# Cross-attention units of TensorE in pairs, and the value product one matmul per head in four column groups

## The chip, the core and the metric

The kernel runs on one core of a Trainium2 chip. The metric is the device time of one launch in microseconds, the median of the runs, lower is better. The engines are TensorE (PE, with its weight loads PEld), VectorE (DVE), ScalarE (ACT), GpSimd (POOL) and SyncE (SP), each with an instruction queue of its own; the DMA transfers are issued from SP and from ACT.

## The reference

Eight batches of 64 queries and 1601 context rows, width 256. A layer norm and a residual stand around each of three layers; the change lies in the first, a cross-attention with 16 heads of width 16:

```python
Qp = Q @ Wq + bq
Kp = K @ Wk + bk
Vp = Kp @ Wv + bv                       # the values are projected from the keys
Qh, Kh, Vh = (a.reshape(B, -1, 16, 16).transpose(0, 2, 1, 3) for a in (Qp, Kp, Vp))
scores = jnp.einsum('bhqd,bhkd->bhqk', Qh, Kh) / math.sqrt(16)
attn = jax.nn.softmax(scores, axis=-1)
Oh = Qh + jnp.einsum('bhqk,bhkd->bhqd', attn, Vh)
```

Behind it come layer norms, one output projection with a GELU, a causal self-attention and a top-1 mixture of eight feed-forward experts, all over the 512 query rows. They are the tail of the kernel.

## The kernel before

**Tiles and units.** The 1601 keys of a batch are 13 tiles (KT = 13: twelve of 128 and one of 65 with a padded last column), in NC = 4 chunks of up to 512. The 16 heads are two groups of 8 (g = 0 and 1). TensorE's work on a batch is cut into units, which an order written out as a list names by a letter and a number:

- **t** (8 units): transposes of the context, two halves of the width for each chunk (L1268).
- **k** (8 units): the key projection, for one group of heads and one chunk; 6 matmuls of 512 columns, three products of split operands for each half of the width (L1286). k 0 to 3 are group 0, k 4 to 7 group 1. The last chunk of each has 66 columns.
- **v** (13 units): the value projection of a key tile, for each half of the width a 512-column and a 256-column matmul (L1299, L1302).
- **b** (26 units, 13 a group): scores in bfloat16 from which only the maximum of each row is taken, with the queries as the stationary side. A full unit is two 512-column matmuls, one for each head of a pair, which write partitions 0 to 63 and 64 to 127 of a bank; the 13th has eight 65-column matmuls for the last key tile (L1324). VectorE reduces each unit to one column of maxima (L1487, L1490).
- **p** is VectorE's: five small steps that make of the maxima of a group the three bfloat16 parts of the negative row maximum (L1499 to L1508). **m** transposes them on TensorE (L1337), and ScalarE copies them into `qst` (L1183), the queries with the maximum as further rows of the contraction.
- **s** (26 units): the exact scores minus the maximum, keys on the partitions, 8 matmuls of 64 columns (L1353). ScalarE takes the exponential of the 128x512 result into `prob` (L1193).
- **a** (26 units): the value product. A unit has 4 matmuls, one for each pair of heads and key tile: 34 weights (two heads of 16 values and a one, whose column gives the sum of the softmax) by 128 columns (two heads of 64 queries), to partitions 0 to 33 or 64 to 97 of `bkO`, by the parity of the pair (L1369). The operands are f32, and each is two records in the trace. Half of what is computed, the values of one head by the probabilities of the other, is not used.
- **o**: ScalarE copies `bkO` to `osb` in two copies of 34x512 (L1208), TensorE transposes it in four blocks of 128 (L1383), and VectorE divides by the sums (L1515 to L1521).

**The order.** There is no scheduler: each engine walks the same list and waits on semaphores. A batch is `between_batches() + value_order() + score_order(0, True)`. `between_batches` has the t and k units of this batch with the s and a units of group 1 of the batch before mixed in: EARLY = 3 of these are spread up to the fourth k unit, and the rest stands in equal shares ahead of the other four k units. `value_order` has the v units; between them stand the b units of group 0, two behind each of v1 to v6 and the last behind v7, then p after v9 and m after v10. `score_order(0, True)` goes s, b, a: one score unit, one maximum unit of group 1 and one product two units behind, and at its end m of group 1. After the last batch, `TAIL_ORDER` holds the s and a units of its group 1 with parts of the tail's chain at the places that CHAIN_EARLY names.

**Banks.** The b units go through two PSUM banks in turn (`bkX`, 3 and 4), so b number n waits on TensorE until VectorE has reduced number n - 2. The s units have `bkS` (5 and 6), and `bkO` is bank 7 for all of a batch's products.

**The keys' way.** `stack_keys` needs the projected keys of each head in three bfloat16 parts as rows of `kst`. VectorE and POOL make the parts `kp` (L1474, L1481, L1104), the SP queue writes them to DRAM as `k_parts` (L1040, `write_keys`) and loads them again in the stacked layout, 12 loads of 200 KB for a group of heads, called a train here (L1049, `stack_keys`); the first six loads serve the first four heads of the group. On the SP queue the writes and the train of group 0 stand ahead of the writes and the train of group 1. The b unit 0 of a group waits for the first half of the train, its unit 6 (the seventh) for the second half.

## Time and profile before

| | |
|---|---|
| Time, median of 3 runs | 666.01 us (665.71 to 667.83) |
| The profiled execution's own time | 662.42 us |
| Its span | 660.3 us |
| Mean granted clock of TensorE | 0.937 |
| TensorE busy | 581.6 us, 88% of the span |
| VectorE, ScalarE, GpSimd busy | 51%, 46%, 27% |
| Moved by DMA | 103.77 MB, mean 157 GB/s |

The profiled execution is one execution of the same program; its own time is 2.1 us above its span and 3.6 us below the median. A batch takes 57.9 us in it (the m units of group 1 of the batches 2 to 8 follow each other at that distance), and the batches together fill the span up to about 510 us; the rest is the tail. A granted clock of 1.00 is TensorE's 2.4 GHz, 0.50 is 1.2 GHz. In rows of groups of matmuls, the time of a row runs to the modelled end of its last matmul; where the next row starts before that end, the distance of the two starts is what the unit takes. An arrow in brackets gives the idle time ahead of a row and what ended it.

### The profile page before, as it was taken

To read this page: it belongs to the slowest core of one execution; us is meant where nothing else is said; L and a number is where in the kernel's file an instruction comes from. 1 tells how busy PE (TensorE), PEld (TensorE's weight loads), DVE (VectorE), ACT (ScalarE), POOL (GpSimd) and SP (SyncE) were. 2 spreads that over 40 slices of the span, in tenths; PEclk is the share of its full clock that TensorE was granted. 3 is DMA by queue.
4 is the path that set the end of the run, shared out by engine and by line. 5 is a ranking of instruction groups with operands and counts; after the bars stand their busy time and mean duration, and the time that the engine had idled before them with its cause. 6 is when DMAs were issued, how large, how long until landed. Compare 5 with 4: busy or idle time off the path is not lost.

```text
span 660.3 us, 15335 instructions
## 1 busy us (share of the span) xinstructions
PE 581.6 (88%) x5429; PEld 402.7 (61%) x5429; DVE 339.3 (51%) x736; ACT 302.8 (46%) x578; POOL 175.9 (27%) x241
## 2 busy tenths in 40 slices
PE   3867999999999999999999999999998455499997
PEld 2654667567666766766676676667666324256665
DVE  3645663665565376556636655663661656322221
ACT  2412665555565555556555555655555121022222
POOL 2224322502332250233225023313540100400111
PEclk9966999999999999999999999999999575589999
DMA  9688637815863781586378158607820910268882
GB/s 226 137 238 220 136 109 201 216 29 191 210 145 99 199 211 37 187 213 147 99 197 220 31 183 214 149 0 198 214 52 1 267 53 0 77 226 288 293 294 80
DMA packets 67446, 103.77 MB, mean 157 GB/s; under 512 B 7616, under 2 KB 46257, under 8 KB 67424
## 3 DMA queue, kind: packets, MB, share of 16 engines
q1 hardware_dynamic: 53312, 88.79, 50.5%
q10 hardware_dynamic: 13296, 13.12, 6.7%
q0 software_dynamic: 816, 1.58, 0.7%
q8 instruction: 13, 0.21, 0.1%
q14 instruction: 9, 0.07, 0.0%
HBM read 77.86 MB, written 25.59 MB: 157 GB/s over the span
## 4 chain that ended last, share of the span: by engine, by line
PE 70%; DVE 10%; DMA 6%; issue 5%; ACT 3%; SPq 2%; POOL 2%; DVEq 0%; POOLq 0%; ACTq 0%
PE bank L1369 15%; PE bank L1324 9%; PE bank L1286 9%; PE bank L1353 9%; PE bank L1299 8%; PE bank L723 5%; PE bank L742 4%; PE bank L1302 3%; PE bank L1268 2%; DMA kst<-k_parts 2%; DVE cxT_part L1463 2%; DMA x_sb<-in_x 1%; DVE mx L1487 1%; POOL kp L1104 1%; DVE res L1474 1%
## 5 line engine op out<-in xcount | busy, mean ns | idle before, releaser
L1487 DVE TENSOR_REDUCE mx<-bank 128x1 f32<-128x512 f32 x192 | 126.6, 688 | 65.7 <-PE bank L1324 65.2
L1193 ACT ACTIVATE prob<-bank 128x512 f32<-128x512 f32 (+1 forms) x208 | 123.2, 594 | 61.8 <-PE bank L1353 61.1
L1369 PE MATMUL bank<-prob,vaug 128*34 128x128 f32 (+1 forms) x1664 | 123.3, 275 | 0.0
L1104 POOL TENSOR_TENSOR kp<-res,kp 128x512 bf16<-128x512 f32 x64 | 59.3, 926 | 177.1 <-DVE kp L1481 175.9
L1286 PE MATMUL bank<-cxT_part,wk_part 128*128 128x512 f32 (+1 forms) x384 | 93.9, 383 | 2.9 <-DVE res L1474 2.9
L1202 ACT ACTIVATE res<-bank 128x512 f32<-128x512 f32 (+1 forms) x104 | 61.2, 597 | 71.6 <-PE bank L1302 54.6
L1369 PEld LDWEIGHTS bank<-prob,vaug 128*34 128x34 f32 (+1 forms) x1664 | 84.8, 111 | 11.7 <-issue 0.7
L1353 PEld LDWEIGHTS bank<-qst,kst 99*128 99x128 bf16 (+1 forms) x1664 | 61.0, 100 | 47.4 <-issue 30.4
L1120 POOL TENSOR_TENSOR vaug<-res 128x256 f32<-128x256 f32 (+1 forms) x104 | 75.3, 734 | 54.2 <-ACT res L1202 54.2
L1299 PE MATMUL bank<-wkv_parts,cxT_part 128*128 128x512 f32 (+1 forms) x208 | 87.5, 445 | 2.0 <-DVE qtok L1543 2.0
L1474 DVE SCALAR_TENSOR_TENSOR res<-bank,bkc,kp 128x512 f32<-128x512 f32 x64 | 40.5, 633 | 92.1 <-ACT kp L1178 92.1
L1353 PE MATMUL bank<-qst,kst 99*128 (+2 forms) x1664 | 85.2, 195 | 1.1 <-ACT qst L1183 0.7
L1324 PE MATMUL bank<-kst,qb 96*64 96x512 bf16 (+1 forms) x512 | 76.9, 354 | 6.0 <-DMA kst<-k_parts 3.7
L1286 PEld LDWEIGHTS bank<-cxT_part,wk_part 128*128 128x128 f32 x384 | 63.8, 193 | 18.1 <-issue 5.5
L1178 ACT ACTIVATE kp<-bank,bkc 128x512 bf16<-128x512 f32 x64 | 38.1, 597 | 59.7 <-PE bank L1286 59.5
L1302 PE MATMUL bank<-wkv_parts,cxT_part 128*128 128x256 f32 (+1 forms) x208 | 59.2, 285 | 0.0
L1299 PEld LDWEIGHTS bank<-wkv_parts,cxT_part 128*128 128x128 f32 (+1 forms) x208 | 39.0, 188 | 27.0 <-issue 11.5
L1268 PE MATMUL bank<-ident,cx 128*128 128x128 f32 (+1 forms) x208 | 34.9, 293 | 21.4 <-DVE cxT_part L1463 12.0
L1463 DVE TENSOR_TENSOR cxT_part<-bank,cxT_part 128x512 fp32r<-128x512 f32 (+1 forms) x64 | 35.0, 571 | 24.6 <-ACT cxT_part L1167 24.3
L1324 PEld LDWEIGHTS bank<-kst,qb 96*64 96x64 bf16 x512 | 23.0, 108 | 32.6 <-DVE mx L1487 14.6
L1268 PEld LDWEIGHTS bank<-ident,cx 128*128 128x128 f32 (+1 forms) x208 | 24.0, 147 | 29.9 <-DVE cxT_part L1463 13.8
L625 ACT ACTIVATE hT<-bank,b1c 128x128 f32<-128x128 f32 x72 | 19.5, 382 | 47.8 <-PE bank L732 47.8
(183 smaller groups left out, 530.8 us busy)
## 6 DMA issues: line engine op xcount, KB each, us to landing
kst<-k_parts SPq DMA_DIRECT2D x192, 200.1 KB, 5.2
w_sb<-in_L_ffn_W SPq DMA_DIRECT2D x18, 1024.0 KB, 5.9
cx<-in_ctx ACTq DMA_DIRECT2D x24, 512.0 KB, 4.4
k_parts<-kp SPq DMA_DIRECT2D x48, 256.0 KB, 4.6
k_parts<-kp SPq DMA_DIRECT2D x48, 144.2 KB, 4.2
qst<-q_parts SPq DMA_DIRECT2D x6, 256.0 KB, 4.9
a_slots<-empty SPq DMA_DIRECT2D x1, 1419.0 KB, 12.3
x_slots<-empty SPq DMA_DIRECT2D x1, 1408.0 KB, 6.2
```

The costliest lines, as they stand in the source:

```text
L1104: pool.tensor_tensor(kp[2][:, g, c * CH * P:c * CH * P + w], res[:, k % RR, 0:w], kp[1][:, g, c * CH * P:c * CH * P + w], ALU.subtract).th ...
L1120: pool.tensor_tensor(vaug[0:r, t, :, 0:DH], res[0:r, t % RR, 0:D].rearrange("p (h d) -> p h d", d=DH), res[0:r, t % RR, D:2 * D].rearrange ...
L1193: act.activation(prob[0:rows_, n % RP, :], bkS[n % 2][0:rows_, :], ACT.Exp).then_inc(s_exp, 1)
L1202: act.activation(res[0:keys(n), n % RR, :], bkV[n % 2][0:keys(n), :], ACT.Copy).then_inc(s_vcp, 1)
L1268: mm = pe.transpose(bkT[n % 2][:, (t % CH) * P:(t % CH) * P + keys(t)], cx[0:keys(t), t, kt * P:(kt + 1) * P], ident[0:keys(t), 0:keys(t)])
L1286: mm = pe.matmul(bkK[n % 3][:, 0:w], wk2[wp][:, k, g * P:(g + 1) * P], cxT[xp][:, k, c * CH * P:c * CH * P + w], start=(k == 0 and wp == x ...
L1299: pe.matmul(bkV[n % 2][0:keys(n), :], cxT[0][:, k, at], wkv2[:, k, :, :].rearrange("p a n -> p (a n)"), start=(k == 0), stop=False, skip_g ...
L1302: mm = pe.matmul(bkV[n % 2][0:keys(n), 0:D], cxT[1][:, k, at], wkv2[:, k, 0, :], start=False, stop=(k == KD - 1), skip_group_check=True)
L1324: mm = pe.matmul(bkX[n % 2][64 * e:64 * e + SQ, at:at + w], qb[:, h, :], kst[0:QR, h, key:key + w], start=True, stop=True)
L1353: mm = pe.matmul(bkS[n % 2][0:keys(t), at:at + SQ], kst[0:KR, h, t * P:t * P + keys(t)], qst[0:KR, h, bass.ds(b * SQ, SQ)], start=True, st ...
L1369: mm = pe.matmul(bkO[r:r + 2 * VW, (jj // 2) * P:(jj // 2 + 1) * P], vaug[0:keys(t), t, 2 * jj:2 * jj + 2, :].rearrange("p h v -> p (h v)" ...
L1487: dve.tensor_reduce(mx[:, g * NPJ + j, c:c + 1], bkX[n % 2][:, :], AX.X, ALU.max).then_inc(s_mx, 1)
```

## The change

**The product.** A unit of products has one matmul per head and key tile: 17 weights (16 values and the one) by 64 columns, 8 matmuls and 16 records a unit instead of 4 and 8. Head h writes partitions 32 * (h % 4) and up, so the heads of four successive numbers lie in four groups of 32 columns of the array. All 26 products of a batch fill 256 columns of `bkO` instead of 512. VectorE clears `bkO` once at the start (semaphore `s_oz`); `osb` loses its own memset on POOL. There is one copy of 128x256 from `bkO` to `osb`, two transposes instead of four, and VectorE's last steps read the new layout with as many instructions as before.

**The order.** `score_order` goes in pairs: two s, two b, two products of the pair before (three b units in the first round, so that the b units run one ahead); p of group 1 stands behind the last b. `value_order` places the b units of group 0 as 4, 3, 3, 3 behind v3, v5, v7 and v9, p after v9, and m after v11 instead of v10. `between_batches` has EARLY = 4 instead of 3, then four s or a units ahead of each k unit. The chain's parts in the tail order move by one place where they stood on even places.

**Banks.** The b units of group 0 have four banks (3, 4, 5 and 6, the s banks being free there), those of group 1 three (3, 4 and 2, the value bank being free there), so they wait for the maximum four or three units back; the third unit of group 1 also waits for the last value tile's copy. A k unit after the first three waits for all maxima of the batch before, by a constant.

```diff
-        bkX = [bank[3], bank[4]]
+        def bkX(n):
+            return [bank[3], bank[4], bank[5], bank[6]][n % 4] if n < UG else [bank[3], bank[4], bank[2]][(n - UG) % 3]
...
-        osb = ab("osb", [P, H // 4 * P])
+        osb = ab("osb", [P, H // 4 * SQ])
...
-        CHAIN_EARLY = {1: "a0", 4: "a1", 6: "a2", 8: "a3"}
+        CHAIN_EARLY = {1: "a0", 5: "a1", 7: "a2", 9: "a3"}
...
             order, w = [("v", 0), ("o", 0)], 0
             for t in range(1, KT):
                 order.append(("v", t))
-                while w < min(UG, (UG * t + KT - 7) // (KT - 6)):
-                    order.append(("b", w))
-                    w += 1
+                if t % 2 and t >= 3:
+                    while w < min(UG, 4 + (t - 3) // 2 * 3):
+                        order.append(("b", w))
+                        w += 1
                 if t == KT - 4:
                     order.append(("p", 0))
-                if t == KT - 3:
+                if t == KT - 2:
                     order.append(("m", 0))
...
             order, w = [], 0
-            for n in range(UG + 2):
-                if n < UG:
-                    order.append(("s", g * UG + n))
-                while beside and w < min(UG, n + 2):
+            for n in range(0, UG + 2, 2):
+                order += [("s", g * UG + m) for m in range(n, min(UG, n + 2))]
+                while beside and w < min(UG, n + 3):
                     order.append(("b", UG + w))
                     w += 1
-                if beside and n == UG - 2:
-                    order.append(("p", 1))
-                if n >= 2:
-                    order.append(("a", g * UG + n - 2))
+                    if w == UG:
+                        order.append(("p", 1))
+                order += [("a", g * UG + m) for m in range(max(0, n - 2), min(UG, n))]
             return order + ([("m", 1)] if beside else [])
-        EARLY = 3
+        EARLY = 4
...
+                elif unit_ != ("k", NKP - 1):
+                    at = EARLY + 4 * (n - early)
+                    order += scores[at:at + 4]
                 else:
-                    rest, left = scores[EARLY:], len(keys_) - early
-                    order += rest[(n - early) * len(rest) // left:(n - early + 1) * len(rest) // left]
+                    order += scores[EARLY + 4 * (n - early):]
...
-                    pool.memset(osb[:, :], 0.0).then_inc(s_ones, 1)
...
-                        for half in range(2):
-                            r = 64 * half
-                            act.activation(osb[r:r + 2 * VW, :], bkO[r:r + 2 * VW, :], ACT.Copy
-                                           ).then_inc(s_ocp, 1)
+                        act.activation(osb[:, :], bkO[:, 0:H // 4 * SQ], ACT.Copy).then_inc(s_ocp, 1)
...
-                            pe.wait_ge(s_mx, i * UB - 1 + n)
+                            pe.wait_ge(s_mx, i * UB)
...
-                        if n >= 2:
-                            pe.wait_ge(s_mx, i * UB + n - 1)
-                        else:
+                        if n >= UG:
+                            pe.wait_ge(s_mx, i * UB + max(UG, n - 2))
+                            if u == 2:
+                                pe.wait_ge(s_vcp, i * NV + NV)
+                        elif n >= 4:
+                            pe.wait_ge(s_mx, i * UB + n - 3)
+                        elif n < 2:
                             pe.wait_ge(s_res, i * NKP + NKP - 1 + n)
...
                         for j, t, place in unit(u):
-                            jj = g * NPJ + j
-                            r = 64 * (jj % 2)
-                            mm = pe.matmul(bkO[r:r + 2 * VW, (jj // 2) * P:(jj // 2 + 1) * P],
-                                           vaug[0:keys(t), t, 2 * jj:2 * jj + 2, :].rearrange("p h v -> p (h v)"),
-                                           prob[0:keys(t), n % RP, place * P:(place + 1) * P],
-                                           start=(t == 0 and jj < 2), stop=(t == KT - 1),
-                                           skip_group_check=True)
+                            for e in range(2):
+                                h = g * HG + 2 * j + e
+                                r = 32 * (h % 4)
+                                mm = pe.matmul(bkO[r:r + VW, (h // 4) * SQ:(h // 4 + 1) * SQ], vaug[0:keys(t), t, h, :],
+                                               prob[0:keys(t), n % RP, place * P + e * SQ:place * P + (e + 1) * SQ],
+                                               start=(t == 0 and h < 4), stop=(t == KT - 1), skip_group_check=True)
...
-                        for blk in range(H // 4):
+                        for blk in range(H // 8):
...
+            dve.memset(bkO[:, :], 0.0).then_inc(s_oz, 1)
```

The three pieces below are the instructions in TensorE's own queue in the order of the program (the line, the operation, output and inputs, tile, and how many in a row). REGISTER_ALU rows compute a semaphore's count ahead of a wait. The lines of the kernel after stand some 2 to 10 higher.

TensorE **between two batches**, at the key projections of group 1 (L1286 before, L1288 after), with s units (L1353, L1359) and products (L1369, L1378) of group 1 of the batch before. Before:

```order
L1278 REGISTER_ALU
L1286 MATMUL bank<-cxT_part,wk_part 128x512 x6
L1348 REGISTER_ALU
L1353 MATMUL bank<-qst,kst 128x64 x8
L1369 MATMUL bank<-prob,vaug 34x128 x4
L1348 REGISTER_ALU
L1353 MATMUL bank<-qst,kst 128x64 x8
L1369 MATMUL bank<-prob,vaug 34x128 x4
```

After:

```order
L1280 REGISTER_ALU
L1288 MATMUL bank<-cxT_part,wk_part 128x512 x6
L1378 MATMUL bank<-prob,vaug 17x64 x16
L1354 REGISTER_ALU
L1359 MATMUL bank<-qst,kst 128x64 x8
L1354 REGISTER_ALU
L1359 MATMUL bank<-qst,kst 128x64 x8
L1280 REGISTER_ALU
L1288 MATMUL bank<-cxT_part,wk_part 128x512 x6
```

Single s and a units in turn have become two units of products (16 matmuls) and then two of scores.

TensorE **in the value stage**: b units of group 0 (L1324, L1330) among the value tiles (four matmuls each, L1299 and L1302, or L1301 and L1304). Before:

```order
L1313 REGISTER_ALU
L1324 MATMUL bank<-kst,qb 64x512 x2
L1313 REGISTER_ALU
L1324 MATMUL bank<-kst,qb 64x512 x2
L1292 REGISTER_ALU
L1299 MATMUL bank<-wkv_parts,cxT_part 128x512
L1302 MATMUL bank<-wkv_parts,cxT_part 128x256
L1299 MATMUL bank<-wkv_parts,cxT_part 128x512
L1302 MATMUL bank<-wkv_parts,cxT_part 128x256
```

After:

```order
L1319 REGISTER_ALU
L1330 MATMUL bank<-kst,qb 64x512 x2
L1319 REGISTER_ALU
L1330 MATMUL bank<-kst,qb 64x512 x2
L1319 REGISTER_ALU
L1330 MATMUL bank<-kst,qb 64x512 x2
L1294 REGISTER_ALU
L1301 MATMUL bank<-wkv_parts,cxT_part 128x512
L1304 MATMUL bank<-wkv_parts,cxT_part 128x256
L1301 MATMUL bank<-wkv_parts,cxT_part 128x512
L1304 MATMUL bank<-wkv_parts,cxT_part 128x256
```

Three b units stand in a row where there were two; these are the ones behind v7. Two value tiles follow until the last three, behind v9, where before every tile up to v7 had its own.

TensorE **in the score stage**, s, b of group 1 and a. Before:

```order
L1353 MATMUL bank<-qst,kst 128x64 x8
L1313 REGISTER_ALU
L1324 MATMUL bank<-kst,qb 64x512 x2
L1362 REGISTER_ALU
L1369 MATMUL bank<-prob,vaug 34x128 x4
L1353 MATMUL bank<-qst,kst 128x64 x8
L1313 REGISTER_ALU
L1324 MATMUL bank<-kst,qb 64x512 x2
L1369 MATMUL bank<-prob,vaug 34x128 x4
```

After:

```order
L1359 MATMUL bank<-qst,kst 128x64 x16
L1315 REGISTER_ALU
L1330 MATMUL bank<-kst,qb 64x512 x2
L1315 REGISTER_ALU
L1330 MATMUL bank<-kst,qb 64x512 x2
L1378 MATMUL bank<-prob,vaug 17x64 x16
L1359 MATMUL bank<-qst,kst 128x64 x16
L1315 REGISTER_ALU
```

One step of the order now holds two units of each kind.

## Rows read from the trace of the kernel before

**Rows 1.** The page: busy us of each engine, share of the span, instructions.

```profile
PE 581.6 (88%) x5429; PEld 402.7 (61%) x5429; DVE 339.3 (51%) x736; ACT 302.8 (46%) x578; POOL 175.9 (27%) x241
```

**Rows 2.** Stretches: length; busy us PE, PEld, DVE, ACT, POOL; clock, DMA share, GB/s.

```profile
48.00:51.00 3.00, 1.01 (x5) 0.58 (x4) 2.25 (x4) 0.00 (x0) 0.19 (x1) 0.99 1.07 226
51.00:54.00 3.00, 2.19 (x8) 1.49 (x6) 0.60 (x1) 0.63 (x2) 2.33 (x3) 0.50 1.05 234
...
61.00:511.00 450.00, 434.56 (x4864) 303.03 (x4862) 254.63 (x493) 256.03 (x455) 138.25 (x192) 1.00 0.56 144
```

**Rows 3.** Time line of the SP queue, one batch: start us, us, what.

```profile
278.34 7.59 SPq L1049 DMA_DIRECT2D kst<-k_parts  x12
...
295.63 7.58 SPq L1049 DMA_DIRECT2D kst<-k_parts  x12
```

**Rows 4.** Stretches as in rows 2: the first key train and the writes behind it.

```profile
278.50:294.00 15.50, 15.45 (x161) 10.83 (x157) 6.43 (x15) 8.21 (x15) 5.74 (x7) 1.00 0.96 231
```

**Rows 5.** Issues in 285.2:285.7, 298.8:299.4, 302.3:303: count, KB, us to landing.

```profile
kst<-k_parts SPq DMA_DIRECT2D x2, 200.1 KB, 6.5
...
kst<-k_parts SPq DMA_DIRECT2D x1, 200.1 KB, 4.8
...
kst<-k_parts SPq DMA_DIRECT2D x2, 200.1 KB, 6.1
```

**Rows 6.** TensorE time line: b and m units of batches 5 and 2.

```profile
295.03 0.41 PE L1324 MATMUL bank<-kst,qb 96*64 96x512 bf16 x2
...
309.82 0.41 PE L1324 MATMUL bank<-kst,qb 96*64 96x512 bf16 x2
...
319.01 0.39 PE L1337 MATMUL bank<-identb,mpt 128*3 128x128 bf16 x4
...
130.97 0.63 PE L1324 MATMUL bank<-kst,qb 96*64 96x512 bf16 x4 [0.81 <-DMA kst<-k_parts]
```

**Rows 7.** TensorE's time line, the rhythm s b a, and the 65-column b unit.

```profile
258.60 0.32 PE L1324 MATMUL bank<-kst,qb 96*64 96x65 bf16 x8
258.75 0.61 PE L1369 MATMUL bank<-prob,vaug 128*34 128x128 f32 x8
...
306.13 0.41 PE L1353 MATMUL bank<-qst,kst 99*128 x8
306.47 0.41 PE L1324 MATMUL bank<-kst,qb 96*64 96x512 bf16 x2
306.71 0.61 PE L1369 MATMUL bank<-prob,vaug 128*34 128x128 f32 x8
307.25 0.41 PE L1353 MATMUL bank<-qst,kst 99*128 x8
```

**Rows 8.** TensorE's time line between two batches: two k units and the first v.

```profile
271.82 0.39 PE L1286 MATMUL bank<-cxT_part,wk_part 128*128 128x66 f32 x2
...
274.95 1.68 PE L1286 MATMUL bank<-cxT_part,wk_part 128*128 128x512 f32 x6
...
288.35 0.48 PE L1299 MATMUL bank<-wkv_parts,cxT_part 128*128 128x512 f32 x1
```

**Rows 9.** TensorE's time line after the loop: m, then two s units.

```profile
492.73 0.39 PE L1337 MATMUL bank<-identb,mpt 128*3 128x128 bf16 x4
...
493.79 0.64 PE L1353 MATMUL bank<-qst,kst 99*128 99x64 bf16 x16 [0.68 <-ACT qst L1183]
```

**Rows 10.** Time line of VectorE: maxima, and the first and last of the small steps.

```profile
305.05 2.56 DVE L1487 TENSOR_REDUCE mx<-bank 128x1 f32<-128x512 f32 x4 [2.72 <-PE bank L1324]
...
316.87 0.43 DVE L1490 TENSOR_REDUCE mx<-bank 128x4 f32<-128x260 f32 x1 [0.33 <-PE bank L1324]
...
318.51 0.17 DVE L1508 TENSOR_TENSOR mpt<-nr,mpt 128x4 bf16<-128x4 f32 x1
```

**Rows 11.** Time line where the last batch's products end.

```profile
509.18 1.21 ACT L1208 ACTIVATE osb<-bank 34x512 f32<-34x512 f32 x2 [0.86 <-PE bank L1369]
...
510.44 0.66 PE L1383 MATMUL bank<-ident,osb 128*128 128x128 f32 x4 [1.31 <-ACT osb L1208]
```

More of the change, by code:

```diff
@@ L186, in perceiver_kernel @@
         mpt = ab("mpt", [P, NPJ, 4], BF16)
-        rec = ab("rec", [P, H // 4, 2])
+        rec = ab("rec", [P, H // 8, 4])
         attn.close()
@@ L284, in perceiver_kernel @@
         s_ocp = sem("s_ocp")
+        s_oz = sem("s_oz")
         s_otr = sem("s_otr")
@@ L1323, in body @@
                                 h = g * HG + 2 * j + e
-                                mm = pe.matmul(bkX[n % 2][64 * e:64 * e + SQ, at:at + w],
+                                mm = pe.matmul(bkX(n)[64 * e:64 * e + SQ, at:at + w],
                                                qb[:, h, :],
@@ L1362, in body @@
                             pe.wait_ge(s_vev, i * NV + NV)
-                            if not first:
-                                pe.wait_ge(s_ocp, 2 * i)
+                            if first:
+                                pe.wait_ge(s_oz, 1)
+                            else:
+                                pe.wait_ge(s_ocp, i)
                         pe.wait_ge(s_exp, b * UB + n + 1)
                         for j, t, place in unit(u):
-                            jj = g * NPJ + j
-                            r = 64 * (jj % 2)
-                            mm = pe.matmul(bkO[r:r + 2 * VW, (jj // 2) * P:(jj // 2 + 1) * P],
-                                           vaug[0:keys(t), t, 2 * jj:2 * jj + 2, :].rearrange("p h v -> p (h v)"),
-                                           prob[0:keys(t), n % RP, place * P:(place + 1) * P],
-                                           start=(t == 0 and jj < 2), stop=(t == KT - 1),
-                                           skip_group_check=True)
+                            for e in range(2):
[4 more added lines that the diff above has]
+                                               start=(t == 0 and h < 4), stop=(t == KT - 1), skip_group_check=True)
                         mm.then_inc(s_pv, 1)
                     elif kind == "o" and not first:
-                        pe.wait_ge(s_ocp, 2 * i)
+                        pe.wait_ge(s_ocp, i)
                         if order is not TAIL_ORDER:
```

23 lines of the change are left out of this document (12 added, 11 removed).

## The prediction

> **What bounds the kernel now.** The page comes first: TensorE is busy for 581.6 us, 88% of the span, the next engine for 51% [rows 1]. From 61 to 511 us the loop over batches keeps it busy 434.56 of 450 us at the full clock [rows 2]; no other engine gets near. So TensorE seems to be the bound. One more question decides this case: what would be late next? I take one batch apart, the one whose last row-maximum transpose (unit m of group 1) stands at 319.01 us [rows 6].
>
> The SP queue shows two trains of key loads in it: 12 issues from 278.34 and 12 from 295.63 us [rows 3]. The transfers run without a hole from the first train until the key writes are through (DMA share 0.96 from 278.5 to 294) [rows 4], the second train waits for the key writes between them, and its last two issues land 6.1 us (median) after they go out, so the last at about 302.6 + 6.1 = 308.7 us [rows 5]. The b unit that needs it, the seventh of group 1, starts at 309.82 us [rows 6]: **1.1 us of slack**. In the second batch the first b unit of group 1 even waits 0.81 us for the loads [rows 6]. So the chain of key loads takes nearly as long as TensorE's own work.
>
> **The value product.** A unit issues 8 matmul records (4 products, two records each for f32) of 128 columns and 34 weights. From its start to the next unit it takes 0.54 us, 306.71 to 307.25 [rows 7]. Two column groups already run at once: the two 512-column matmuls of a b unit, one per group, need 0.24 us from 306.47 to 306.71 [rows 7], where a projection matmul of 512 columns alone has 0.25 us (six in 1.68 us with some 0.17 us of modelled end) [rows 8]. Sixteen s matmuls in a row take 0.64 us, again with 0.17 of end, so 0.235 us a unit [rows 9]; the same unit before a b takes 0.34 [rows 7]. The 0.10 us between is the price of going from whole-width to 64-wide matmuls; so an a unit is 0.44 us of products and 0.10 of such a switch. After the change a unit has 16 records of 64 columns, in four groups. Each group streams two products of 64 columns where it had two of 128, so half: 0.22 us. Bounds: 0.44 (no more than two at once) and 0.22; nearest row for short matmuls in groups is the 65-column b unit, 8 weight loads and matmuls in 0.15 us, 19 ns each [rows 7]; 16 of them would be 0.30. I take 0.23.
>
> The Trainium skill, TensorE: Matmul & The Clock Gate, Part 1, says start-to-start never drops below about 25 ns however small the matmul is. The 19 ns of the 65-column unit disagree; by the page a unit would be 0.40 us. The mechanism is a rival below.
>
> **Switches.** In the score stage the order is s b a, two switches of 0.10 us a unit (b to a stays 64 wide: 306.47 to 306.71 holds no gap). In pairs it is s s b b a a with three in two units if going from 64 wide to 32 wide costs one as well. No row has such a step; bounds 0 and 0.10, I take 0.10. The Trainium skill, TensorEngine Tiling (Array Packing), Key Properties, says a change of tiling mode drains the engine, whatever the modes; the trace agrees for the ones it has. Two units cost now 2 x 1.115 = 2.23 us (306.13 to 307.25 is one) [rows 7]; then 0.47 + 0.48 + 0.46 + 3 x 0.10 = **1.71 us**. VectorE needs 2 x 0.66 us for the two maxima (four in 2.56) [rows 10], ScalarE 2 x 0.60 by the size of its copies [rows 11]: hidden.
>
> **Between the batches** the stretch from the end of the fourth k unit, which starts at 271.82, to the first value tile at 288.35 [rows 8] takes some 15.8 us. Thirteen products by 0.21 are 2.7 us; changes between whole-width and narrow matmuls fall from 22 to 12, 1.0 us; one s unit has moved ahead, 0.2: 3.9 us saved per batch. **None of it arrives.** The loads do not move: their trains follow from the fourth k unit, which keeps its place. TensorE then waits. Walking forward from 284.4 us: v0 to v3, four b units, v4, v5, two b units, then the seventh b waits for the second half of train one (last issue 285.3 + 6.5 [rows 5] = 291.9) until 292.0, where it ran at 295.03 before [rows 6]: 3.0 of the 3.9 us are left. From here b units stand in threes, the last three after v9. VectorE has three maxima (1.3 + 0.43) and the five small steps (1.81 us with the last maximum, 316.87 to 318.68 [rows 10]) behind them and delivers at 300.2; the m unit, now after v11, stands ready at 298.5 and waits 1.7 us. After v12, s, s the first b of group 1 is ready at 301.9 and waits until 303.7 for the first half of train two (its sixth issue, at 299, lands 4.8 us on [rows 5]). Its seventh b would be ready at 307.0 and waits until 308.7 + 0.1 = **308.8** instead of 309.82.
>
> **The sum.** (1) The seventh b of group 1 moves to the landing: 1.0 us here, nothing in a batch that waits already, such as the second [rows 6]; 0.5 on average, 8 x 0.5 = 4.0 us. (2) From there to the m unit: before 309.82 to 319.01 [rows 6], 9.2 us. After: b 0.24, switch 0.10, a a 0.46, two rounds of 1.71, then s s, b and the short b 1.06, last b done at 5.3; VectorE is one maximum behind (5.95 + 0.05), then its last maximum and the five steps, 1.81, so m at 7.8 us. TensorE alone would be done at about 7.0: **VectorE binds** these last microseconds. 8 x 1.4 = 11.2 us. (3) At the start of each batch four s units now stand among the transposes, exponentials between ScalarE's copies: 7 x 0.2 = 1.4 us lost; bounds 0 and 0.5 each. (4) After the loop no loads are waited for: from m at 492.73 to the output transposes at 510.44 it is 17.7 us [rows 9, 11]. Thirteen s and a units, three changes for two units instead of four, and ScalarE's 13 x 0.60 as the next bound, with the two blocks of the chain (3.5 us) inside: 13.2 to the last product; then one copy of 128x256, about 0.4 us by half of a 128x512, for two of 0.60 (1.21) [rows 11]. 13.9 for 17.7, 3.8 us. The cleared bank at the start sits where VectorE waits for the first weights; without the osb memset ScalarE starts earlier, while TensorE has yet to wait for the first keys: nothing. Total 4.0 + 11.2 - 1.4 + 3.8 = 17.6 us. The profiled execution is 662.4 us by its own time, 644.8 after; the median of the runs lies 3.6 above it, so **648 us**.
>
> **Rivals.** *The clock falls.* The grant fell to 0.50 (1.2 GHz) at 51 us, after a stretch with 1.01 of 3.00 us busy; in the full loop, 97% busy, it never did [rows 2]. My walk leaves TensorE idle 1.7 us before m, 1.8 before the first b of group 1 and 1.8 before the seventh: between 298.5 and 303.7 it works 1.6 us. That lies between the cases seen. If it falls in each batch, some 2.4 us of remaining work run at half speed, less what the waits swallow: 1.2 us a batch, 8 x 1.2 = 9.6, 658 us. Chance 0.25. The Trainium skill, TensorE: Matmul & The Clock Gate, Part 1, holds that idle gaps bring the clock down; the trace agrees at 51 us, with the numbers above.
>
> *No more than two at once.* If the four groups don't overlap, or matmuls start no faster than s units show (0.235 / 8 = 29 ns [rows 9], 16 x 29 = 0.47 us a unit), the a unit gains nothing. Then the stretch of (2) is 9.4 us, (4) 1.2 instead of 3.8, and 4.0 - 1.6 - 1.4 + 1.2 = 2.2: 664 us. Against it: the pairs of b and the 65-column unit. Chance 0.12.
>
> *Slower: instructions.* The change doubles weight loads and matmuls of the product, 1664 to 3328. If the engine can't fetch a load and a matmul in less than the 62 ns that the s b a rhythm shows on average (18 in 1.115 us [rows 7]), a unit costs 16 x 0.062 = 0.99 us, 0.55 more in each of 208 units, 114 us, less about 0.1 of switches in each, 21: 759 us (the key trains give no cover, they follow the fourth k unit). It decides from some 34 ns, where 16 of them cost the 0.10 more than 0.44 that the switches give. Against it: sixteen s matmuls in 0.64 us. Chance 0.05.
>
> *More than that.* If the loads land earlier since TensorE releases VectorE and POOL earlier, (1) grows; the transfers without a hole speak against it. 1 us a batch, 640 us. Chance 0.06.
>
> **How the numbers follow.** Likeliest, 0.52: 648 us, own range 643 to 653 ((1), (3) and (4) with their bounds). With the clock case up to 660 and the early side to 641, 0.83 is held. Of the no-overlap case half falls on either side of 664.0, the 0.3% that a measurement here can tell from no change. Faster 0.89, same 0.05, slower 0.06.
>
> **What would show it.** Right: product units 0.23 us; rounds of 1.7 us; TensorE idle in front of L1330 of some 4 to 5 us a batch, released by DMA kst<-k_parts, and 1.7 in front of the m unit (L1343), released by VectorE; each batch some 2 us shorter; key trains at the same distance from the fourth k unit. Wrong: granted clock under 1.00 inside the loop; product units of 0.4 us or more; the second train landing at another distance from the fourth k unit (36.9 us before, 271.82 to 308.7 [rows 5, 8]).

## The result: 4.4% slower, and the profile after

| | before | after |
|---|---|---|
| Median | 666.92 us (665.71 to 668.93, 4 runs) | 696.24 us (695.10 to 697.27, 4 runs) |
| Ratio, 95% interval | | 1.0443 (1.0407 to 1.0478) |
| Span of the profiled execution | 660.3 us | 693.0 us |
| Mean granted clock of TensorE | 0.937 | 0.867 |

Here and below, a median is over all executions of a kernel, and a ratio leaves out those that took over 1.5% more than its fastest.

The forecast was 648 us, in a range of 641 to 660. The kernel became 29 us slower where 18 us of gain were expected, though each unit took at the full clock what the prediction said of it.

The page of the kernel after, first part (busy us, share of the span, instructions), answers to [rows 1]; the two lines under it are its slices of the granted clock and the row of the queue that carries instructions.

```profile
PE 560.7 (81%) x7077; PEld 392.5 (57%) x7077; DVE 333.8 (48%) x737; ACT 291.7 (42%) x570; POOL 174.9 (25%) x240
...
PEclk9968899889978987897799789979998756579999
...
q8 instruction: 71, 1.16, 0.7%
```

TensorE has less to do and waits more. In the page of before the clock row shows 9 without a break from the fifth slice to the thirty-first, and the instruction row reads 13 packets and 0.21 MB. Those 58 further packets are the one line of the page that nothing in the prediction answers to.

Where the time went is seen from one turn of the loop. TensorE's time line of the kernel after, around the place where one turn ends and the next begins (start us, us, what, and in brackets the idle time ahead and what ended it):

```profile
335.50 1.17 PE L1378 MATMUL bank<-prob,vaug 128*17 128x64 f32 x48
336.72 0.39 PE L1343 MATMUL bank<-identb,mpt 128*3 128x128 bf16 x4
340.70 1.46 PE L1270 MATMUL bank<-ident,cx 128*128 128x128 f32 x8 [3.59 <-issue]
342.85 1.97 PE L1270 MATMUL bank<-ident,cx 128*128 128x128 f32 x8 [0.69 <-DVE cxT_part L1471]
```

Before, the first transposes of the next batch stood 0.32 us behind m:

```profile
319.01 0.39 PE L1337 MATMUL bank<-identb,mpt 128*3 128x128 bf16 x4
319.33 0.66 PE L1268 MATMUL bank<-ident,cx 128*128 128x128 f32 x4
```

Now there are 4.0 us, and the release is "issue": no engine and no transfer that the profile shows was waited for. What fills the pause is the branch that ends the loop's body. The time line leaves branches out, but the rows of the loop's own line have them: how many, shortest, median and longest in ns, and the first and last start in us, before and then after:

```profile
L999 PEldq COMPARE_BRANCH  x7: 76/208/235, 145.2 to 492.4; - x7
L1005 PEldq COMPARE_BRANCH  x7: 83/3410/3874, 143.8 to 529.6; - x7
```

The branch back to the head of the loop, taken six times (the seventh leaves the loop and is the shortest), took 0.21 to 0.23 us before and takes 3.30 to 3.87 us now. There are six such places (eight batches; the first is outside the loop and seven are turns of it); at them m and the transposes are 3.7 to 4.2 us apart, 3.4 to 3.9 more than before.

Stretches of the same batch: length, busy us of TensorE, granted clock, DMA share, GB/s.

```profile
336.80:340.50 3.70, 0.31 (x4) 1.00 0.02 4
341.60:348.30 6.70, 6.01 (x29) 0.52 0.46 149
...
321.00:331.00 10.00, 9.26 (x135) 0.50 0.57 118
```

The clock falls to 1.2 GHz twice in a batch: behind the pause at the turn, and once more at 321 us, behind the waits that the prediction did foresee. Those waits, in the same time line:

```profile
318.67 0.38 PE L1343 MATMUL bank<-identb,mpt 128*3 128x128 bf16 x4 [1.72 <-DVE mpt L1516]
...
322.10 1.49 PE L1330 MATMUL bank<-kst,qb 96*64 96x512 bf16 x6 [0.74 <-DMA kst<-k_parts]
```

The table of the next section splits the time of a turn into four parts that follow each other: from the fourth k unit to the last landing of the second key train (L), from there to the seventh b unit of group 1 (S), from it to m of group 1 (M), and from m to the next fourth k unit (T). All are means over the seven turns of one profiled execution of each kernel (T: over the six between them), worked out from the starts of these units and the landings. The last columns give the time at half clock in a turn, from the records of the granted clock, and the instructions recorded for TensorE in one.

### The profile page after: what moved, and what is told of

It is laid out like the page before. It is cut to its first block, busy times and chain, and to the rows that moved or that the text cites. A ratio compares the mean times of both kernels' runs of the same rounds, so it can differ in the third digit from the quotient of the medians.

```text
span 693.0 us, 18617 instructions
## 1 busy us (share of the span) xinstructions
PE 560.7 (81%) x7077; PEld 392.5 (57%) x7077; DVE 333.8 (48%) x737; ACT 291.7 (42%) x570; POOL 174.9 (25%) x240
## 4 chain that ended last, share of the span: by engine, by line
PE 33%; DMA 21%; SPq 18%; issue 10%; DVE 9%; POOL 5%; ACT 2%; DVEq 0%; POOLq 0%; ACTq 0%
SPq L1055 13%; DMA k_parts<-kp 11%; DMA kst<-k_parts 6%; PE bank L1330 6%; PE bank L1359 5%; PE bank L1378 4%; SPq L1046 4%; POOL kp L1110 4%; PE bank L727 4%; PE bank L746 4%; PE bank L1270 3%; PE bank L1288 3%; DMA w_sb<-in_L_ffn_W 2%; DMA x_sb<-in_x 1%; DVE res L1482 1%
## 5 line engine op out<-in xcount | busy, mean ns | idle before, releaser
L1198 ACT ACTIVATE prob<-bank 128x512 f32<-128x512 f32 (+1 forms) x208 | 115.6, 595 | 80.8 <-PE bank L1359 78.8
L1288 PE MATMUL bank<-cxT_part,wk_part 128*128 128x512 f32 (+1 forms) x384 | 99.2, 399 | 2.9 <-DVE res L1482 2.9
L1330 PE MATMUL bank<-kst,qb 96*64 96x512 bf16 (+1 forms) x512 | 74.4, 401 | 22.7 <-DMA kst<-k_parts 22.5
L1359 PE MATMUL bank<-qst,kst 99*128 (+2 forms) x1664 | 85.4, 206 | 2.0 <-ACT qst L1188 0.7
L1301 PE MATMUL bank<-wkv_parts,cxT_part 128*128 128x512 f32 (+1 forms) x208 | 83.4, 430 | 4.1 <-ACT res L1207 2.0
L1359 PEld LDWEIGHTS bank<-qst,kst 99*128 99x128 bf16 (+1 forms) x1664 | 70.0, 107 | 24.7 <-issue 13.4
L1378 PE MATMUL bank<-prob,vaug 128*17 128x64 f32 (+1 forms) x3328 | 74.5, 234 | 1.8
L1288 PEld LDWEIGHTS bank<-cxT_part,wk_part 128*128 128x128 f32 x384 | 67.6, 204 | 14.1 <-DVE res L1482 3.4
L1270 PE MATMUL bank<-ident,cx 128*128 128x128 f32 (+1 forms) x208 | 41.9, 344 | 40.9 <-issue 21.2
L1378 PEld LDWEIGHTS bank<-prob,vaug 128*17 128x17 f32 (+1 forms) x3328 | 53.7, 104 | 35.2 <-ACT prob L1198 18.4
L1270 PEld LDWEIGHTS bank<-ident,cx 128*128 128x128 f32 (+1 forms) x208 | 31.5, 178 | 51.7 <-issue 35.5
L1304 PE MATMUL bank<-wkv_parts,cxT_part 128*128 128x256 f32 (+1 forms) x208 | 59.5, 286 | 0.1
L1301 PEld LDWEIGHTS bank<-wkv_parts,cxT_part 128*128 128x128 f32 (+1 forms) x208 | 39.0, 187 | 24.1 <-ACT res L1207 8.0
L1330 PEld LDWEIGHTS bank<-kst,qb 96*64 96x64 bf16 x512 | 22.5, 117 | 45.8 <-issue 20.8
L1172 ACT ACTIVATE cxT_part<-bank 128x512 fp32r<-128x512 f32 (+1 forms) x64 | 31.9, 504 | 39.2 <-PE bank L1270 38.6
```

The costliest lines, as they stand in the source:

```text
L1198: act.activation(prob[0:rows_, n % RP, :], bkS[n % 2][0:rows_, :], ACT.Exp).then_inc(s_exp, 1)
L1270: mm = pe.transpose(bkT[n % 2][:, (t % CH) * P:(t % CH) * P + keys(t)], cx[0:keys(t), t, kt * P:(kt + 1) * P], ident[0:keys(t), 0:keys(t)])
L1288: mm = pe.matmul(bkK[n % 3][:, 0:w], wk2[wp][:, k, g * P:(g + 1) * P], cxT[xp][:, k, c * CH * P:c * CH * P + w], start=(k == 0 and wp == x ...
L1301: pe.matmul(bkV[n % 2][0:keys(n), :], cxT[0][:, k, at], wkv2[:, k, :, :].rearrange("p a n -> p (a n)"), start=(k == 0), stop=False, skip_g ...
L1330: mm = pe.matmul(bkX(n)[64 * e:64 * e + SQ, at:at + w], qb[:, h, :], kst[0:QR, h, key:key + w], start=True, stop=True)
L1359: mm = pe.matmul(bkS[n % 2][0:keys(t), at:at + SQ], kst[0:KR, h, t * P:t * P + keys(t)], qst[0:KR, h, bass.ds(b * SQ, SQ)], start=True, st ...
```

## The experiments

| kernel | median us | turn | L | S | M | T | half clock | instructions |
|---|---|---|---|---|---|---|---|---|
| before | 665.0 to 666.9 | 58.00 | 37.4 | 0.7 | 9.20 | 10.7 | 0 | 1337 |
| after | 696.2 | 63.4 | 38.6 | 0.5 | 8.8 | 16.3 | 14.1 | 1747 |
| after, loop written out | 664.1 | 58.6 | 38.5 | 0.3 | 8.8 | 11.0 | 10.2 | no loop |
| order alone | 667.4 | 58.6 | 37.7 | 0.7 | 8.95 | 11.2 | 2.0 | 1335 |
| product alone | 739.7 | 68.8 | 38.9 | 1.9 | 12.8 | 16.0 | 28.2 | 1748 |
| before + 206 | 671.2 | 58.7 | 37.2 | 1.7 | 9.20 | 10.7 | 0 | 1543 |
| before + 299 | 747.7 | 70.0 | 38.6 | 3.2 | 11.1 | 18.1 | 14.1 | 1636 |
| before + 416 | 784.1 | 75.0 | 38.8 | 5.9 | 14.1 | 17.3 | 13.2 | 1753 |
| written out and filled | 669.3 | 59.2 | 39.1 | 0.0 | 9.1 | 11.0 | 3.9 | no loop |
| mixed | 662.6 | 57.9 | 37.2 | 0.1 | 9.1 | 11.5 | 4.4 | 1539 |
| mixed and filled (3, 6) | **656.0** | 56.7 | 37.7 | 0.1 | 7.52 | 11.3 | 0 | 1557 |
| mixed and filled (5, 9) | 657.0 | 57.8 | 37.7 | 0.6 | 8.0 | 11.5 | 2.0 | 1567 |
| mixed, filled, written out | 663.2 | 58.4 | 38.5 | 0.6 | 8.3 | 11.0 | 3.4 | no loop |

(For the kernels from "before + 206" on, the instruction counts are 1337 or 1747 plus or minus what the edit adds to or takes from the loop's body.)

**The loop written out.** Only TensorE's loop was changed:

```diff
-            over_batches(ET.PE, lambda i, first: body(i, first, batch_order(first)))
+            for i in range(NB):
+                body(i, i == 0, batch_order(i == 0))
```

Expected: 

> The changed kernel with TensorE's loop over the batches written out eight times; every other engine keeps its loop. Theory A (code): the idle time of 3.6 us at the start of each turn of TensorE's loop, and the instruction transfers that the loop did not show before, come from a loop body that grew from 1337 to 1747 instructions; written out, the code is read straight ahead, the seven idle stretches (25 us) and the half clock behind each go, and the median is 648 to 658 us; the clock still falls in the value stage, behind the wait ahead of the m unit. Rival B (waits): the idle stretch belongs to the boundary of the batches (context loads, the emptied banks), so it stays and the time stays at 696 us.

Measured 664.1 us, ratio to before 0.9958 (0.9925 to 0.9991): 32 us less than the looped kernel. At the same place of its time line:

```profile
323.20 0.39 PE L1343 MATMUL bank<-identb,mpt 128*3 128x128 bf16 x4
323.52 0.66 PE L1270 MATMUL bank<-ident,cx 128*128 128x128 f32 x4
```

The pause is gone, and T is 11.0 instead of 16.3 us. Rival B falls. The time lies 6 us above the upper end of what was expected: L and M are no better than in the loop.

**Each half alone.** The order alone puts the old product, its copies and its banks' layout back; the product alone puts the new one into the kernel before.

Expected of the order alone: 

> The new order and banks with the product as it was before (4 matmuls of 34 weights by 128 columns a unit). Theory A (code): TensorE's loop body is back at about 1335 instructions, no idle stretch at the turn of the loop; units cost 0.2 us more than in the changed kernel, so TensorE waits less for keys; 660 to 668 us. Rival B (waits of the new order bring the clock down and open the gap at the turn): still over 680 us, with a granted clock of 0.5 in each batch.

Expected of the product alone: 

> The new product with its copies and transposes in the old order and banks. Theory A (code): the loop body has some 1750 instructions, so the idle stretch of 3 to 4 us at each turn of the loop is there with the half clock behind it: 685 to 697 us. Rival B (the new order is the cause): no idle stretch, product units of 0.23 us, 650 to 660 us.

Measured 667.4 us, ratio 1.0026 (0.9994 to 1.0058), and 739.7 us (729.3 to 741.4 in four runs), ratio 1.1012 (1.0904 to 1.1119). The pause follows the product, not the order: the order alone has no pause and 13 instruction packets, the product alone has one of 2.9 to 3.4 us at each of six turns and 71 packets. That the product alone is 33 to 45 us slower than both together was not expected. It is at half clock for 28.2 us of a turn, and M takes 12.8 us, all of it at half clock. Its first batch has the same stretch at the full clock, and takes 9.0 us there, 0.6 of them idle; so the half clock makes up some 4 of the 12.8 us. The order has its share as well: in s, b, a order there are three changes of width a unit where pairs have one and a half. A unit of each kind takes 1.02 us in that first batch, 80.25 to 81.27, and 0.85 in pairs:

```profile
80.25 0.41 PE L1350 MATMUL bank<-qst,kst 99*128 99x64 bf16 x8
80.58 0.41 PE L1321 MATMUL bank<-kst,qb 96*64 96x512 bf16 x2
80.92 0.42 PE L1369 MATMUL bank<-prob,vaug 128*17 128x64 f32 x16
81.27 0.41 PE L1350 MATMUL bank<-qst,kst 99*128 99x64 bf16 x8
```

**Code that does nothing.** If the size of the body is the cause, it must not matter what the instructions are. Into the kernel before go waits for a semaphore that arrived at the start:

```diff
+                    if not first and order is not TAIL_ORDER:
+                        for _ in range({"s": 10, "a": 10, "b": 10, "v": 4}.get(kind, 0)):
+                            pe.wait_ge(s_wk2, 1)
```

Two such waits make one instruction: this adds 416. Half of each number adds 206; 8, 8, 6 and 2 add 299.

Expected of 416: 

> The kernel before, with 416 more instructions in TensorE's loop body that do nothing: waits for a semaphore that has long arrived, 10 ahead of each s, a and b unit, 4 ahead of each v unit, none outside the loop. Theory A (code): 1753 instructions in the body are as many as in the changed kernel, so every turn has an idle stretch of 3 to 4 us and the half clock behind it, and the instruction transfers rise from 9 to some 65 in the loop: 690 to 705 us. Rival B (the size of the code plays no part): only what the waits themselves take to pass, 666 to 675 us.

Expected of 206: 

> The kernel before with 206 more waits for a semaphore that has long arrived in TensorE's loop body, 1543 instructions instead of 1337 (the run with 416 had 1753). Theory A: the limit lies between 1337 and 1747. If it lies under 1543, each turn shows the idle stretch of 3 to 4 us and some 9 instruction transfers, and the time is 700 to 725 us (half of what 416 of them cost by themselves, and the whole of the idle stretch). If it lies over 1543 there is no idle stretch, no instruction transfer after the first turn, and the key trains take 37 us from the fourth k unit as before instead of 38.7: 670 to 690 us. Rival (the waits themselves open the gap): an idle stretch of half the length.

Expected of 299: 

> The kernel before with 299 needless waits in TensorE's loop body, 1636 instructions; 1543 had no idle stretch at the turn of the loop, 1753 had one of 3.3 us. Theory A (a limit on the size of the body): either no idle stretch and no instruction transfers after the first turn, 675 to 700 us, or the full stretch of 3 to 4 us in each turn and 8 or 9 transfers in each, over 725 us; nothing between. Rival (a cost that grows with the number of instructions): an idle stretch of 1 to 2.5 us.

Measured 784.1, 671.2 and 747.7 us (ratios 1.1773, 1.0112 and 1.1223). TensorE's time lines at the turn, of the kernel with 206, then with 299, then with 416:

```profile
265.88 0.38 PE L1340 MATMUL bank<-identb,mpt 128*3 128x128 bf16 x4
266.21 0.65 PE L1271 MATMUL bank<-ident,cx 128*128 128x128 f32 x4
```

```profile
294.31 0.39 PE L1340 MATMUL bank<-identb,mpt 128*3 128x128 bf16 x4
298.34 1.75 PE L1271 MATMUL bank<-ident,cx 128*128 128x128 f32 x7 [3.64 <-issue]
301.33 1.23 PE L1271 MATMUL bank<-ident,cx 128*128 128x128 f32 x5 [1.24 <-issue]
```

```profile
308.44 0.39 PE L1340 MATMUL bank<-identb,mpt 128*3 128x128 bf16 x4
312.33 1.03 PE L1271 MATMUL bank<-ident,cx 128*128 128x128 f32 x7 [3.51 <-issue]
```

The instruction rows of their pages, in the same order:

```profile
q8 instruction: 14, 0.23, 0.2%
```

```profile
q8 instruction: 68, 1.11, 0.7%
```

```profile
q8 instruction: 69, 1.13, 0.6%
```

It is all or nothing: 1543 instructions pass with a branch of 0.24 us at most and without a further packet in the later turns, 1636 have a branch of 3.8 to 4.3 us and 9 packets in each. A cost that grows with the count falls. The two larger kernels are far above what was expected of them, and that is not the pause: M grows from 9.20 to 11.1 and 14.1 us, so four or five needless instructions ahead of a unit (three ahead of the b units in the kernel with 299) are more than TensorE's queue can pass beside the matmuls, while two or three cost M nothing; those of the kernel with 206 are seen in S, 1.0 us a turn. The pause by itself is read from the time lines; T holds needless instructions and half clock besides.

**Is it the clock behind the waits?** In the written-out kernel TensorE gets useless matmuls where it would wait, into a bank that nobody reads then: 8 ahead of m of group 0, 6 ahead of the first b unit of group 1, 5 ahead of the seventh b unit of group 0, all like this:

```diff
+                            for _ in range(6):
+                                pe.matmul(bank[0][0:SQ, :], qb[:, 0, :], kst[0:QR, 0, 0:512], start=True, stop=True)
                             pe.wait_ge(l_kst[2 * g], i * 96 + 96)
```

Expected: 

> The written-out kernel with filling work for TensorE where it waits in each batch: 8 matmuls of 512 columns ahead of the wait of m of group 0, 6 ahead of the first b unit of group 1, 5 ahead of the seventh b unit of group 0; they write a bank that nobody reads then. Theory C (clock): the idle stretches of 2.0, 1.3 to 2.6 and 1.2 to 1.9 us bring the clock down for 10 us in each batch, which costs some 1 us behind the last landing and some 0.4 us at the start of the next batch; filled, the clock stays at 1.00 in the loop, and the time falls by 7 x 1.2 = 8 us or more against the written-out kernel (664.1), to 652 to 657 us. Rival D (only the landings of the key loads count, the half clock is hidden in the waits): within 2 us of 664.

Measured 669.3 us, ratio 1.0045 (1.0009 to 1.0080): 5 us more than written out without filling, a miss for theory C. But the profile does not say that the clock is without worth. The time at half clock fell from 10.2 to 3.9 us a turn, and the places where it fell moved: TensorE now waits 1.4 to 2.2 us at the seventh b unit of group 1, which had no filling, and M ranges from 7.52 to 11.5 us, by whether the clock fell there. And L grew to 39.1 us, which takes away what is won. So the filling has to go to the last wait ahead of M, and into a kernel without the long trains.

**A loop that fits.** Between two batches a faster product only lengthens the wait for keys, as the prediction argued. So the new product goes to group 0 alone, whose products stand in the score stage, and group 1 keeps the old one; the value stage keeps its old order. The copy to `osb` has 384 columns, with three transposes.

```diff
                         for j, t, place in unit(u):
+                            if g:
+                                jj = g * NPJ + j
+                                r = 64 * (jj % 2)
+                                mm = pe.matmul(bkO[r:r + 2 * VW, (jj // 2 - 1) * P:(jj // 2) * P],
+                                               vaug[0:keys(t), t, 2 * jj:2 * jj + 2, :].rearrange("p h v -> p (h v)"),
+                                               prob[0:keys(t), n % RP, place * P:(place + 1) * P],
+                                               start=(t == 0 and j < 2), stop=(t == KT - 1), skip_group_check=True)
+                                continue
                             for e in range(2):
```

Expected: 

> In a loop again: products of group 0 with one matmul per head in four column groups (they stand in the score stage), those of group 1 with the old one per pair of heads (they stand between the batches, where TensorE would only wait longer), value stage in the order before, score stage in pairs. The loop body has 1539 instructions. Theory A with a limit over 1543: no idle stretch at the turn, clock at 1.00 in the loop, the stretch from the seventh b unit of group 1 to the m unit 7.8 instead of 9.2 us, so 1.4 us a batch and up to 0.5 from the slack in front of it: 648 to 656 us, faster than both. With a limit under 1539: the idle stretch is back and the time is 675 to 690 us. Rival D (the trains bound everything): 664 to 668 us.

Measured 662.6 us, ratio 0.9964 (0.9935 to 0.9994): no pause and L back at 37.2 us, but 6 us above the upper end of what was expected. M shows most of why. In two turns it is 7.5 us, in the others 9.0 to 11.6. And T is 0.8 above that of the kernel before. TensorE's time line in one of the latter, and the stretch behind the wait (columns as above):

```profile
192.05 0.64 PE L1329 MATMUL bank<-kst,qb 96*64 96x512 bf16 x2 [1.80 <-DMA kst<-k_parts]
192.62 1.06 PE L1385 MATMUL bank<-prob,vaug 128*17 128x64 f32 x32
193.61 1.03 PE L1358 MATMUL bank<-qst,kst 99*128 x16
194.57 1.06 PE L1329 MATMUL bank<-kst,qb 96*64 96x512 bf16 x4
195.56 1.06 PE L1385 MATMUL bank<-prob,vaug 128*17 128x64 f32 x32
```

```profile
192.00:202.00 10.00, 9.95 (x196) 0.50 0.00 0
```

A round of two units, 193.61 to 196.55, takes 2.94 us there, and 1.70 at the full clock. The next two kernels fill exactly this wait, and the one ahead of the first b unit of group 1:

```diff
+                        if g and not first and u in (0, FC * NPJ // 2):
+                            for _ in range({0: 3}.get(u, 6)):
+                                pe.matmul(bank[0][0:SQ, :], qb[:, 0, :], kst[0:QR, 0, 0:512], start=True, stop=True)
```

Expected of 3 and 6: 

> The mixed kernel (new product for group 0 only, in a loop of 1539 instructions) with filling work in each turn: 3 matmuls of 512 columns ahead of the first b unit of group 1 and 6 ahead of the seventh, where TensorE waits 0.8 and 2.1 us for the key loads; 18 more instructions. Theory C (clock): the mixed kernel's turns took 55.5 us where the clock held behind these waits and 57 to 60 where it fell; with the waits filled it holds in nearly all, the stretch from the seventh b unit to m is 7.5 us in each, and the median is 648 to 654 us. Rival D (what comes behind the last landing is not ruled by the clock, or the filling delays the b units itself): 660 to 665 us.

Expected of 5 and 9: 

> The same with 5 and 9 filling matmuls instead of 3 and 6: 1.1 and 1.9 us of work at the full clock, as long as the waits themselves. Theory C: the clock falls in fewer turns still, the time is within 2 us of the run with 3 and 6. Rival D: each turn is longer by what the filling overhangs the landings, up to 0.5 us a turn, 3 to 4 us slower than with 3 and 6.

Measured 656.0 us, ratio 0.9863 (0.9826 to 0.9900), and 657.0 us, ratio 0.9860 (0.9832 to 0.9887). **This is the fastest version, 1.4% under the kernel before.** M is 7.52 or 7.53 us in all seven turns of the first. Its time line at the same place, and its clock over six turns:

```profile
309.14 0.41 PE L1332 MATMUL bank<-kst,qb 96*64 96x512 bf16 x2 [0.57 <-DMA kst<-k_parts]
309.48 0.64 PE L1388 MATMUL bank<-prob,vaug 128*17 128x64 f32 x32
310.05 0.64 PE L1361 MATMUL bank<-qst,kst 99*128 x16
310.62 0.63 PE L1332 MATMUL bank<-kst,qb 96*64 96x512 bf16 x4
311.18 0.64 PE L1388 MATMUL bank<-prob,vaug 128*17 128x64 f32 x32
311.75 0.64 PE L1361 MATMUL bank<-qst,kst 99*128 x16
```

```profile
130.00:486.00 356.00, 338.80 (x4725) 1.00 0.60 153
```

The mechanism of theory C stands, with its place corrected, though 656.0 lies 2 us above the range given for it. More filling changes nothing outside the intervals. It is no guarantee either: in the profiled execution of the kernel with 5 and 9, at 662.4 us its longest, TensorE still waited 1.9 us ahead of the first b unit of group 1 in one turn, and the clock fell there for 10 us.

**Do instruction transfers delay the keys?** The last run writes the loop of the fastest version out, with the same edit as in the first.

Expected: 

> The mixed kernel with 3 and 6 filling matmuls, the fastest so far (656.0 us), with TensorE's loop written out eight times and nothing else changed, so that its code is loaded in every batch where the loop of 1557 instructions is loaded once. Theory E (code loading delays the key trains): in each kernel whose code was loaded in every batch the last key load landed 38.0 to 39.4 us behind the fourth k unit, and 36.4 to 37.9 us in those with the code at rest; so here it lands 1.5 us later in each batch, and the time rises by 7 x 1.5 = 10 us to 664 to 668 us. Rival F (the longer trains came from the order or the clock of those kernels): trains of 37 us and 656 us as in the loop.

Measured 663.2 us, ratio 0.9959 (0.9923 to 0.9995), 7 us more than with the loop. L rises from 37.7 to 38.5 us, 0.8 a turn where 1.5 was expected, and the clock falls in three turns again. S and M are 0.5 and 0.8 higher, T 0.3 lower: less than half of the longer turn is L. So written-out code goes with a longer L here, by about half of what I took. From this pair alone that is weak, as single turns overlap (36.9 to 38.4 us in the loop, 37.8 to 39.5 written out). The table agrees: the seven kernels with code loaded in every turn have an L of 38.5 or more, the six others 37.7 or less. The half clock is not what separates them, as "before + 416" has next to none of it within L and stands at 38.8. What in the transfers lengthens L was not found.

## Why the prediction was wrong

**The step that failed** is the start of each batch. The prediction has there only (3), 0.2 us a batch for the four s units among the transposes. T grew by 5.6 us. Half of the change, twice the instructions in the product, was priced as work for the queue (the rival "slower: instructions", 0.05), from some 34 ns a pair on; their size as code in a loop was put at nothing, without a reason. It cost a branch of 3.3 to 3.9 us in each of six turns, and half clock behind it. The page of before had the row for it: 13 instruction packets, of which 9 fell between 61 and 511 us, six of them in the first turn. A loop of seven turns that loads its code once is a loop that is held on the chip, and whoever adds 410 instructions to 1337 must ask whether it still is.

The Trainium skill, Runtime: NRT & Kernel Launch, Instruction fetch mechanics, gives TensorE an instruction memory of 2048 instructions, filled in blocks of 256, and says that a taken branch to a target outside the current window of two blocks forces a transfer before execution goes on. The trace agrees with the mechanism: six pauses, all in the branch to the head of the loop, and 9 packets of some 16 KB in each turn. It agrees with neither size: by 2048 all these loops would be held and by two blocks none, and here a body of 1567 instructions is held and one of 1636 is not. Whether that limit moves with the place where the body starts in the code was not tested.

**What the pause cost.** Of the 5.3 us between the T of the looped and the written-out kernel, 3.6 are the pause beyond the usual 0.3 (mean of the six), and the rest, 1.7, goes with the half clock behind it (6.8 us of it in most T, none written out). Six times 5.3 is 32 us, which is the difference of the two medians.

**The rival "the clock falls"** (0.25) came true, on top. Its mechanism and place were right: the grant fell between m of group 0 and the first b units of group 1, for 10 us. Its price was 1.2 us a batch. Written out, M is 8.8 us where it is 7.5 at the full clock, so 1.2 us.

**The trains** were taken as bound to the fourth k unit at 37 us. That holds for loops that are held (37.2 to 37.7) and not for the others (38.5 to 39.1). It adds 1.2 us a turn, some 8 us in all, that no term had. The pause with its half clock, the clock behind the waits and the trains make 32, 8 and 8 us: the 48 us between 648 and 696. Smaller misses on both sides, below, about cancel.

**What held.** The rates from the rows of before were right to 0.02 us. In the kernel after, a round of two units at full clock:

```profile
331.81 0.64 PE L1359 MATMUL bank<-qst,kst 99*128 x16
332.38 0.63 PE L1330 MATMUL bank<-kst,qb 96*64 96x512 bf16 x4
332.94 0.64 PE L1378 MATMUL bank<-prob,vaug 128*17 128x64 f32 x32
333.51 0.64 PE L1359 MATMUL bank<-qst,kst 99*128 x16
```

1.70 us for 1.71 predicted. Two product units take 0.57 with one change of width, so 0.23 each if a change is 0.10. The single units of the product alone tell the two apart: one product with its change takes 0.35 (80.92 to 81.27), so a unit takes 0.22 and the change back to full width 0.13. One b unit with its change takes 0.34 and two take 0.56, so the change from 64 to 32 wide, which no row of before had, is some 0.12 for the 0.10 taken. 0.22 is half of the 0.44 of before: the rival "no more than two at once" falls. 32 matmul records of 64 columns in 0.57 us are 18 ns each, the change of width among them. That is under the 25 ns of the Trainium skill, TensorE: Matmul & The Clock Gate, Part 1, as the 19 ns of the prediction were. The wait ahead of m was to be 1.7 us and is 1.72. Term (2) was 9.2 to 7.8; at full clock it is 9.20 to 7.52. Term (4), the way from the last m to the output transposes, was to shrink from 17.7 to 13.9 us:

```profile
529.55 0.39 PE L1343 MATMUL bank<-identb,mpt 128*3 128x128 bf16 x4
...
544.47 0.44 PE L1390 MATMUL bank<-ident,osb 128*128 128x128 f32 x2 [0.50 <-ACT osb L1211]
```

It is 14.9; a part of it ran at half clock. Term (3) was under-sized: T is 11.3 in the mixed and filled kernel and 10.7 before, 0.6 us where 0.2 was taken and 0.5 was the bound. And that the time saved between the batches is only waited out was right too: the idle time ahead of the b units that a key load ended rose from 0.8 to 20.9 us in the loop.

So with the code held, trains at 37.4 and the clock up, the prediction's turn (58.0 less 0.5 and 1.4, plus 0.2) is 56.3 us. The mixed and filled kernel comes to 56.7, with T 0.4 above and M 0.3 below.

## What to carry to other kernels

A change that adds instructions to a loop has a price that stands in no engine's busy time: look at the instruction row of the page before, and at how long the branch at the loop's end takes, ask whether the loop's code is loaded once or in every turn, and count what the change adds; near the limit, spend the added instructions only where the gain reaches the path. When a kernel that was bound by an engine comes to wait for transfers instead, price the clock behind each wait, above all behind the last wait ahead of the stretch that sets the end. There a few useless matmuls can be worth more than the work that was saved.

## What the runs showed that I had not expected

- TensorE's loop body is held up to 1567 instructions and loaded anew in every turn at 1636; then the branch to its head takes 3.3 to 4.3 us instead of 0.2, whatever the instructions are.
- A key train takes 37.2 to 37.7 us from the fourth k unit where code is at rest and 38.5 to 39.1 where it is loaded in every batch, on 0.15 MB a batch of instructions or less beside 9 MB of other traffic. Written-out code is not free either: 7 us between the same kernel with and without its loop, of which L is a part.
- Waits of 1.5 to 2.2 us ahead of the seventh b unit of group 1 had the clock fall behind them in five of seven turns of the mixed kernel (the other two waits were 1.0 and 1.6 us), and it fell in none of the seven with 3 and 6 filling matmuls.
- Two to three needless instructions ahead of each unit cost M nothing (9.20 us), four 1.9 us and five 4.9 us in a stretch of 9.
